# A two-layer mixture of experts: from every expert on every token to tiles of rows sorted by expert

### Which function is being tuned?

```python
x = L0_attn_tokens                                   # (32, 256, 128)
x = x + attn0(layernorm(x))                          # 16 heads of 64, softclamped
x = x + ffn0(layernorm(x))
#   ffn0: X = X + attention with 4 heads of 32;  nx = rmsnorm(X)
#         topw, topi = top_k(softmax(nx @ Wr.T + bias), 2);  topw = softmax(topw)
#         shared = swiglu(nx, sW1, sW2, sW3)                      # on every token
#         h  = silu(einsum('td,efd->etf', nx, eW1)) * einsum('td,efd->etf', nx, eW3)   # F = 128
#         eo = einsum('etf,edf->etd', h, eW2)
#         return X + shared + einsum('te,etd->td', combine, eo)   # combine: zero but for the two chosen
x = x + attn1(layernorm(x))                          # one head of 128
x = x + ffn1(layernorm(x))
#   ffn1: weights, ids = top_k(x @ Wr.T, 2);  weights = softmax(weights)
#         h = einsum('nc,efc->nef', x, W1);  act = h[..., :256] * silu(h[..., 256:])   # F = 256
#         out = einsum('nef,ecf,ne->nc', act, W2, router_weights)
```

### What does the change do?

The shared expert stays as a dense step (`s_up`, `s_down`). For the other eight, each unit computes per token and choice a row number in a DRAM table (expert x 2048 + rank, ranks by a matmul with a triangular matrix), and GpSimd scatters the normed rows there, 128 rows per indirect DMA. Four units make a group. After a group's last scatter the counts per expert become a list of 23 tiles of 256 rows (the largest number that can be needed); for each tile GpSimd fetches the expert's weights and the rows by index, TensorE transposes the rows and computes the expert, and the result goes to another DRAM table. Per token the two result rows are gathered back and added, scaled, into `xg`. The tiles and the second layer of a group are spread over the passes of the next group; those of the last group run after the last pass. At the start the expert weights are split and stored to DRAM and the row tables are filled with zeros. `xs_rows[k]` has 22,272 rows of 512 bytes for each layer.

```diff
-ORDER = """ ... a_scores:3 a_values:1 m_up:0,1 a_scores:4 m_top_c:0 m_down:0,0 m_up:0,2 ... """
+GROUPS = (4, 4, 4, 4)
+SLOTS = 256
+HALVES = SLOTS // P
+TILES = [n * 2 * N // SLOTS + E0 - 1 for n in GROUPS]
+Q2 = """
+    ... m_turn_x:0 a_values:0 m_router:0 m_top_a:0 s_up m_top_b:0
+    a_scores:3 a_values:1 m_rank:0 a_scores:4 m_top_c:0 a_values:2 s_down m_scatter:0 a_scores:5 a_values:3 |
+    a_scores:6 | a_values:4 | a_scores:7 | ...
+"""                                # | : a slot for steps of the group before
+def tile_steps(g, k):
+    n, cost = TILES[g], (0.6, 0.9, 0.6) if k == 0 else (0.6, 1.5, 1.0)
+    out = [([("x_load", (TILE_OF[g, k, 0],)), ("w_load", (TILE_OF[g, k, 0],)), ("x_load", (TILE_OF[g, k, 1],))], 0.3)]
+    for j in range(n + 1):
+        if j < n:
+            out.append(([("t_turn", (TILE_OF[g, k, j],))], cost[0]))
+        if j + 2 < n:
+            out.append(([("x_load", (TILE_OF[g, k, j + 2],))], 0.1))
+        if j:
+            out.append(([("t_down", (TILE_OF[g, k, j - 1],))], cost[2]))
+        if j + 1 < n:
+            out.append(([("w_load", (TILE_OF[g, k, j + 1],))], 0.1))
+        if j < n:
+            out.append(([("t_up", (TILE_OF[g, k, j],))], cost[1]))
+    return [[step] for step in out]
+def group_steps(g):
+    units = range(FIRST_UNIT[g], FIRST_UNIT[g] + GROUPS[g])
+    out = [[([("m_totals", (g, 0))], 1.0)]] + tile_steps(g, 0)
+    out.append([([("m_gather", (units[0], 0))], 1.0)])
+    for n in units:
+        block = [([("m_combine", (n, 0))], 1.2)]
+        if n + 1 in units:
+            block.append(([("m_gather", (n + 1, 0))], 0.2))
+        block += [([step_of(text, n)], 1.1) for text in L_STEPS.split()]
+        out.append(block)
+    out += [[([("m_totals", (g, 1))], 1.0)]] + tile_steps(g, 1)
+    ...
@@ gpsimd
+            def m_scatter(i, k):
+                ...
+                for n in range(2):
+                    for t in range(T):
+                        pool.indirect_dma_start(
+                            out=xs_rows[k], out_offset=bass.IndirectOffsetOnAxis(ap=placed[:, k, n, t:t + 1], axis=0),
+                            in_=xm[:, k, t, :], in_offset=None).then_inc(m.scattered.sem, 16)
+            def w_load(q):
+                ...
+                if q >= 2:
+                    pool.wait_ge(t_y.sem, t_y.at(q - 2, 1))
+                pool.indirect_dma_start(
+                    out=WT[:, q % 2, 0:5 * D * (k + 1)], out_offset=None, in_=wt[k],
+                    in_offset=bass.IndirectOffsetOnAxis(ap=w_index[:, k, j:j + 1], axis=0)).then_inc(t_w[q % 2], 16)
+            def x_load(q):
+                ...
+                if j == 0:
+                    pool.wait_ge(m.indexed.sem, m.indexed.at(g, 1))
+                    pool.wait_ge(m.scattered.sem, m.scattered.at(FIRST_UNIT[g] + GROUPS[g], 0))
+                if q >= 3:
+                    pool.wait_ge(t_turned.sem, t_turned.at(q - 3, 1))
+                pool.indirect_dma_start(out=xs_in[:, q % 3, :], ..., in_=xs_rows[k]..., ...).then_inc(t_x[q % 3], 16)
+            def m_gather(i, k):
+                ...
+                for n in range(2):
+                    for t in range(T):
+                        pool.indirect_dma_start(out=y_in[:, i % 2, n, t, :], ..., in_=y_rows[k], ...)
@@ tensor
-            def m_up(i, k, s):
-                ...
-                w_T(bank(B_TWO), m.gate_col(s)).then_inc(m.gate_psum.sem, 1)
-                ...
-                w_T(bank(B_TWO + 1), m.value_col(s)).then_inc(m.value_psum.sem, 1)
+            def t_part(q, dst, col):
+                width = 2 * D * PARTS[WHICH[q][1]]
+                hi = WT[:, q % 2, col:col + D].bitcast(F32R)
+                lo = WT[:, q % 2, width + col:width + col + D].bitcast(F32R)
+                return split_mm(dst, tTh[:, q % 2, :], tTl[:, q % 2, :], hi, lo, True)
+            def t_up(q):
+                parts = PARTS[WHICH[q][1]]
+                pe.wait_ge(t_w[q % 2], 16 * (q // 2 + 1))
+                pe.wait_ge(t_xl.sem, t_xl.at(q, 1))
+                wait_drained(B_TWO)
+                for j in range(parts):
+                    last = t_part(q, bank(B_TWO)[:, j * SLOTS:(j + 1) * SLOTS], j * D)
+                ...
+            def t_turn(q):
+                pe.wait_ge(t_x[q % 3], 16 * (q // 3 + 1))
+                wait_drained(B_ONE)
+                for c in range(HALVES):
+                    last = pe.transpose(bank(B_ONE)[:, c * P:c * P + P], xs_in[:, q % 3, c * D:c * D + D], ident[:, :])
+                ...
@@ vector
+            def m_combine(i, k):
+                dve.wait_ge(m.gathered[i % 2], 16 * 2 * T * (i // 2 + 1))
+                for n in range(2):
+                    for t in range(T):
+                        row = xg[:, i % LIVE, t, :]
+                        last = dve.scalar_tensor_tensor(row, y_in[:, i % 2, n, t, :], share[:, k, i % LIVE, n, t:t + 1], row,
+                                                        ALU.mult, ALU.add)
+                ...
```

More of the change, by code:

```diff
@@ L75, in pieces @@
     return [(a + k * step, a + (k + 1) * step, vector) for k in range(count)]
-PIECES = (pieces(C_QK, C_FQ, V_NW, 3) + pieces(C_FQ, C_F1, V_G1, 1) + pieces(C_F1, C_LQ, V_G2, 2)
-          + pieces(C_LQ, C_L1, None, 1) + pieces(C_L1, C_RSPLIT, None, 4))
+PIECES = (pieces(C_QK, C_FQ, V_NW, 3) + pieces(C_FQ, C_S1, V_G1, 1) + pieces(C_S1, C_LQ, V_G2, 1)
+          + pieces(C_LQ, C_SPLIT, None, 1))
+EXPERTS = pieces(C_E0, C_E1, V_G2, 2) + pieces(C_E1, C_INPUT, None, 4)
 A_PIECES = 3
-ORDER = """
+GROUPS = (4, 4, 4, 4)
+FIRST_UNIT = [sum(GROUPS[:g]) for g in range(len(GROUPS))]
+GROUP_OF = [g for g, n in enumerate(GROUPS) for _ in range(n)]
+SLOTS = 256
+HALVES = SLOTS // P
+TILES = [n * 2 * N // SLOTS + E0 - 1 for n in GROUPS]
+MOST_TILES = max(TILES)
+PER_EXPERT = max(GROUPS) * N
+LIVE = max(a + b for a, b in zip(GROUPS, GROUPS[1:]))
+PARTS = (1, J1)
+TILE_OF = {}
+for g_ in range(len(GROUPS)):
+    for k_ in range(2):
+        for j_ in range(TILES[g_]):
+            TILE_OF[g_, k_, j_] = len(TILE_OF)
+WHICH = list(TILE_OF)
+Q1 = """
     a_qk:0,0,0 a_qk:0,0,1 f_turn_x a_qk:0,1,0 f_project f_scores:0 f_scores:1 a_scale:0,0,0 a_qk:0,1,1
@@ L120 @@
[L120 to L133, removed]
-    return out
@@ new lines, with step_of @@
+"""
+L_STEPS = """
+    l_norm l_turn_x l_project l_scores:0 l_scores:1 l_theta:0 l_exp:0 l_theta:1 l_turn:0 l_exp:1 l_values:0
+    l_turn:1 l_values:1 l_turn_out l_out l_norm2 m_turn_x:1 m_router:1 m_top_a:1 m_top_b:1 m_rank:1 m_top_c:1
+    m_scatter:1
+"""
+NORM_STEPS = ("b_norm", "f_norm", "l_norm", "l_norm2")
+def step_of(text, unit):
+    name, _, args = text.rstrip("+").partition(":")
+    return name, (unit, *(int(a) for a in args.split(",") if a))
+def tile_steps(g, k):
[13 more added lines that the diff above has]
+    return [[step] for step in out]
@@ new lines, in group_steps @@
+def group_steps(g):
[9 more added lines that the diff above has]
+    out += [[([("m_totals", (g, 1))], 1.0)]] + tile_steps(g, 1)
+    out.append([([("m_gather", (units[0], 1))], 1.0)])
+    for n in units:
+        if n + 1 in units:
+            out.append([([("m_gather", (n + 1, 1))], 0.2)])
+        out.append([([("m_combine", (n, 1))], 1.2)])
+    return out
@@ new lines, in cost_of, with shares, one_pass @@
+def cost_of(block):
+    return sum(cost for _, cost in block)
+def shares(blocks, count):
+    total, out, done = sum(map(cost_of, blocks)), [[] for _ in range(count)], 0.0
+    for block in blocks:
+        out[min(count - 1, int((done + cost_of(block) / 2) / total * count))].extend(block)
+        done += cost_of(block)
+    return out
+def one_pass(n, units, beside):
+    order = []
+    texts = " ".join((Q1, Q2, Q3, Q4)).split()
+    slots, total = sum(len(t) for t in texts if t.startswith("|")), sum(cost for _, cost in beside)
+    seen, done, at = 0, 0.0, 0
+    for text in texts:
+        if text.startswith("|"):
+            seen += len(text)
+            while at < len(beside) and (done + beside[at][1] / 2) * slots <= total * seen:
+                order += beside[at][0]
+                done += beside[at][1]
+                at += 1
+            continue
+        of_a = text.startswith("a_")
+        unit = (n if of_a else n - 1) + text.endswith("+")
+        if 0 <= unit < units:
+            order.append(step_of(text, unit))
+            if n == 0 and text == "a_qk:0,0,0":
+                order.append(("weights", (2,)))
+            if n == 0 and text.startswith("a_values"):
+                order.append(("weights", (int(text[9:]) + A_PIECES,)))
+    assert at == len(beside)
+    return order
@@ new lines, in whole_order @@
+def whole_order(units):
+    order = [("weights", (0,)), ("a_norm", (0, 0)), ("a_centre", (0, 0)), ("a_turn", (0, 0)), ("weights", (1,))]
+    passes = [[] for _ in range(units)]
+    for g in range(len(GROUPS) - 1):
+        first = FIRST_UNIT[g + 1]
+        for n, part in enumerate(shares(group_steps(g), GROUPS[g + 1])):
```

(213 more changed lines are left out.)

490 lines of the change are left out of this document (298 added, 192 removed).

### What does the profiler show before the change?

The page is one execution under the profiler, slowest core; times in us unless marked ns, Lnnn a source line. Parts: engine busy times, 40 slices in busy tenths (PEclk is TensorE's granted clock), DMA queues, the critical chain, the costliest instruction groups (busy, mean ns, idle before and its releaser), DMA issues.

```text
span 3296.6 us, 49966 instructions
## 1 busy us (share of the span) xinstructions
PE 2966.7 (90%) x19680; PEld 2514.3 (76%) x19680; DVE 2169.4 (66%) x5623; ACT 1461.4 (44%) x2305; POOL 489.2 (15%) x246
## 2 busy tenths in 40 slices
PE   5899999999999999999998999989899998999977
PEld 4677777877777877777877778877777877777765
DVE  4467676676767667676676766667676676767655
ACT  3445454444544344354444544355454354445322
POOL 1211111011111011111011111011111011111000
PEclk8899899898999999899999999999999899999968
DMA  2000000000000000000000000000000000000000
GB/s 96 4 1 2 6 3 6 2 1 6 3 6 3 3 4 2 6 3 6 2 2 6 2 6 3 2 4 3 6 3 6 1 3 6 3 6 1 2 3 4
DMA packets 19400, 19.22 MB, mean 6 GB/s; under 512 B 1120, under 2 KB 17888, under 8 KB 19040
## 3 DMA queue, kind: packets, MB, share of 16 engines
q1 hardware_dynamic: 19168, 16.03, 1.5%
HBM read 11.84 MB, written 4.19 MB: 5 GB/s over the span
## 4 chain that ended last, share of the span: by engine, by line
PE 77%; DVE 10%; ACT 8%; issue 2%; POOL 2%; DMA 0%; SPq 0%; POOLq 0%; DVEq 0%; ACTq 0%
PE PS L480 26%; PE PS L560 14%; PE PS L738 11%; PE PS L546 5%; PE PS L532 5%; PE PS L645 4%; PE PS L580 4%; POOL prs L457 2%; PE PS L570 2%; PE PS L622 2%; PE PS L631 2%; DVE ss L944 1%; ACT arena L821 1%; ACT pT L772 1%; ACT arena L768 1%
## 5 line engine op out<-in xcount | busy, mean ns | idle before, releaser
L891 ACT ACTIVATE arena<-PS 128x512 f32<-128x512 f32 x400 | 238.5, 596 | 662.6 <-PE PS L480 662.2
L560 PEld LDWEIGHTS PS<-vx,pT 128*128 128x128 f32 x4096 | 493.2, 193 | 40.0 <-issue 20.5
L560 PE MATMUL PS<-vx,pT 128*128 128x65 f32 x4096 | 497.6, 275 | 4.8 <-DVE arena L966 3.3
L738 PE MATMUL PS<-WF,arena 128*128 128x128 f32 x3200 | 414.4, 279 | 3.3 <-DVE xr L1180 1.7
L452 POOL TENSOR_TENSOR rn<-ss,half_neg 128x16 f32<-128x16 f32 x128 | 375.3, 2950 | 277.3 <-DVE ss L945 277.3
L738 PEld LDWEIGHTS PS<-WF,arena 128*128 128x128 f32 x3200 | 384.3, 192 | 41.8 <-issue 29.2
L480 PE MATMUL PS<-xTh,WH 128*128 128x512 f32 x864 | 384.7, 445 | 26.1 <-DVE xTh L990 19.9
L1159 DVE SCALAR_TENSOR_TENSOR arena<-arena,PS 128x512 f32<-128x512 f32 x400 | 275.1, 688 | 200.7 <-ACT arena L891 197.5
L457 POOL TENSOR_TENSOR prs<-parg,half_neg 128x8 f32<-128x8 f32 (+1 forms) x64 | 74.6, 1166 | 2090.2 <-DVE parg L1047 969.8
L798 ACT ACTIVATE pT<-PS 128x1024 f32<-128x1024 f32 x256 | 258.4, 1021 | 278.0 <-PE PS L546 276.8
L1180 DVE SCALAR_TENSOR_TENSOR xr<-PS,comb,xr 128x128 f32<-128x128 f32 x1024 | 287.6, 343 | 109.3 <-PE PS L738 108.6
(11 more groups left out here) (150 smaller groups left out, 4595.4 us busy)
## 6 DMA issues: line engine op xcount, KB each, us to landing
xin<-in_x SPq DMA_DIRECT2D x32, 128.0 KB, 2.1
out_x<-xr SPq DMA_DIRECT2D x16, 256.0 KB, 2.3
arena<-in_wr SPq DMA_DIRECT2D x7, 512.0 KB, 6.3
WF<-in_wf SPq DMA_DIRECT2D x1, 2240.0 KB, 14.5
arena<-in_wr SPq DMA_DIRECT2D x2, 578.0 KB, 7.3
arena<-in_wr SPq DMA_DIRECT2D x1, 196.0 KB, 7.7
arena<-in_wr SPq DMA_DIRECT2D x1, 144.0 KB, 6.2
VEC<-in_vec SPq DMA_DIRECT2D x1, 128.0 KB, 3.3
```

The lines of the kernel that those rows point to most:

```text
L560: last = pe.matmul(bank(A_OUT)[:, c0:c0 + DH + 1], pT[:, g % 3, e, kc, qc * P:qc * P + P], vx[:, kc, 2 * j + e, :], start=(kc == 0), stop= ...
L738: last = pe.matmul(bank(B_ONE)[:, t * P:t * P + P], hid[:, s % 4, t * P:t * P + P], WF[:, m.down_col(s):m.down_col(s) + D], start=(j == 0) ...
L891: act.activation(th[:, s % 2, :], bank(B_TWO), ACT.Tanh, scale=0.5).then_inc(m.th_ready.sem, 1)
```

### How fast was the old version?

| | before |
|---|---|
| median of three runs | 3300.08 us (3298.72 to 3314.1) |
| the profiled execution | 3298.42 us, span 3296.6 us |
| TensorE matmul busy | 2966.7 us (90%) |
| VectorE busy | 2169.4 us (66%) |
| ScalarE busy | 1461.4 us (44%) |
| GpSimd busy | 489.2 us (15%) |
| granted TensorE clock, mean | 0.948 |
| DMA traffic | 19.22 MB, 6 GB/s on average |
| chain that ended last | TensorE 77%, VectorE 10%, ScalarE 8%, issue 2%, GpSimd 2% |

### What happened to the run time?

The kernel now needs 29.4% more time.

The changed kernel takes 4274.74 us (median of four runs, 4265.07 to 4286.59) against 3303.89 us before: 1.2935 times as long (95% interval 1.2888 to 1.2983). The prediction was 3060 us, and faster.

What follows compares the result with a forecast made beforehand. TensorE was taken to set the pace. Passes of 4 x 120 + 12 x 165 = 2460 us, some 20 us of zeroing and 600 us for the end made about 3080 us, shaded to 3060 us, between 2850 and 3300.

Steps and rivals of the forecast that it cites:

- 56 us of specialist matmuls: In a steady pass of 195 us, TensorE's up products (33 us) and down projections (about 23 us) of the specialists.
- 26 us of tiles: TensorE work returning in each unit's pass: 20 us for the tiles and about 6 us of transposes.
- 120 us for passes without tiles: The first four passes, carrying neither tiles nor the second layer, were to take about 120 us each.
- 600 us for the end: After the last unit's attention, tiles and second layers with no attention beside them: 600 us instead of 177.
- so a pass with tiles beside it should fall to about 165 us: Twelve passes with tiles beside attention: from about 195 us to about 165 us each, as specialist work is cut.
- The rival in the prediction: GpSimd issues about 55 indirect transfers a pass in order; at 3 us each, 195 us a pass, 3450 us; slower: 0.19.
- the spacing of the old steady passes: TensorE's work was priced with consecutive 512-column matmuls starting 0.23 us apart.
- 290 were said: In the end, the two sets of 23 tiles, estimated at 5.5 and 7 us a tile, take 290 us.
- 75 were said: In the end, the first half of the last unit takes 75 us.
- 190 + 45: In the end, four second layers in a row (about 48 us each) take 190 us, gathers and index chains 45 us.
- The 20 us that it gave the zeroing of the rows: At the start, zeroing 23 MB of rows takes some 20 us.

### Why was the prediction wrong?

The prediction took 56 us of specialist matmuls out of a pass of 195 us that TensorE bound, put 26 us of tiles back, and expected 165 us a pass and 120 us for passes without tiles; it expected 600 us for the end and 3060 us in all. The step that failed is "so a pass with tiles beside it should fall to about 165 us", and with it the 120 us for a pass without tiles. Twelve passes with tiles took 2947 us, 246 us each, where 1980 us were expected; the start and the passes before them took 707 us where 500 were expected. That is nearly the whole miss: the last unit's attention ended at 3654 us where 2480 were expected.

The main cause: the dense specialist matmuls were not only TensorE's work, they were also what it did while the chains of attention and of the second layer went through the other engines. Taking them away left the chains, and the new steps brought chains of their own, all on engines that work in order. TensorE stands still 72 us in a pass with tiles, against 16 before. The prediction priced the new steps by TensorE's time for them and not by the time that they hold it.

The trace of before had a row that says so. Its first pass has neither a mixture nor a second layer beside the attention, and took 156 us, TensorE busy for 129 of them:

```profile
49.00:205.00 156.00, 129.06 (x816) 108.81 (x812) 73.95 (x149) 73.07 (x107) 27.41 (x13) 0.84 0.02 6
```

So both mixtures and the second layer together added 42 us to make the 198 us of a steady pass, and taking 56 us of them out could not give 56 back. The passes without tiles of the changed kernel took the same 157 us, not 120.

The work itself was sized about right. Scaled by the granted clock (178 x 0.78 / 0.96, an estimate), TensorE's work in a pass with tiles is 145 us at the old spacing; the prediction's 165 us less 16 us of standing still are 149. What it left out is 56 us more of standing still and about 33 us that the lower clock adds. By steps, the 86 us from 165 to 251 are about 37 for the pass without tiles, 34 for the tiles (5.75 pairs a pass at 10.4 us are 60, where 26 were said) and 15 for the second layers.

- The tiles. With 44 pairs of tiles left out the kernel took 458 us less: 10.4 us a pair, where TensorE's work is 4.6. With the order of a tile's steps changed, so that products stand between transposes and down projection, and a third buffer for the weights, the time fell by 188 us to 4086.7 us; TensorE's wait for VectorE's split fell from 236 to 48 us, and its wait for fetched rows rose from 88 to 196.
- GpSimd's queue. The rival in the prediction named it and asked for 3 us a transfer. Each took 1.26 us, 0.95 of work and 0.30 of issue, and the 880 of them fit beside the head norms: GpSimd is busy 31%. What costs is the place in the queue: a 1 us power for the second layer's norm stood behind up to sixteen transfers, 20 us, and TensorE stood too. With the transfers issued behind the power the kernel took 4063.2 us, 211 us less, 160 of them in eleven passes with tiles (2757 to 2597 us), though half of TensorE's wait for the norms stayed (191 of 372 us). The two changes together gave 389 us, so they are separate costs. The remedy leaves 3886.1 us, still 18% over before.
- The clock. The prediction put TensorE's work at the spacing of the old steady passes, whose granted clock was 0.96; the passes with tiles were granted 0.78, so that TensorE's busy time in a pass did not fall (178 us against 182) although its work did. It costs time by itself: 240 us of unused matmuls put into the waits before the second layer's norm made the kernel 36 us faster (4239.1 us, clock 0.810) although they left up to 14.7 us of the long waits unfilled, and 39 unused matmuls ahead of short waits shortened the passes without tiles from 157 to 147 us. The Trainium skill, Perfetto Trace Analysis, section Matmul Optimizations, says it so: "The matmul engine dynamically scales power based on utilization, so it's important that matmuls execute back-to-back in batches." The trace agrees: behind an 18.77 us wait the 512-column matmuls start 0.43 us apart at a granted clock of 0.50, against 0.23 in the old steady pass (0.99), which are the levels of 1.2 and 2.4 GHz.
- The size of the end. 620 us against 177 before is 443 of the 971 us by which the kernel is slower. The prediction had this term, 600 us, and came near it in part by luck: the 46 tiles took 240 us where 290 were said, the last unit's first half 73 where 75 were said, but second layers, index chains and gathers 307 where 190 + 45 were said. The 20 us that it gave the zeroing of the rows came from no row; unit 1's second norm came 27 us later than before.

Two explanations that the runs do not bear out: a DMA bound (the engines are 14% busy in the passes with tiles; TensorE's waits for fetched rows and weights are 125 us in all) and a full GpSimd (busy 31%). Single landings do hold up chains: VectorE, too, stood 143 us for gathered rows, in 17 waits of up to 15 us; gathering earlier was not tried. The landing times are those of small transfers: the Trainium skill, DMA: Bandwidth & Descriptors, section Anatomy of one DMA, fits 2.0 us plus the bytes at 436 GB/s for a transfer issued by GpSimd, an estimate of 2.15 us for 64 KB; the scatters and gathers landed in 2.2 and 2.5 us (medians). The fetches of rows and weights took longer, 3.5 and 4.5 us.

What stays open: how the time of a pass without tiles divides between waits and clock. By the scaling above its 158 us (mean of three) are 115 us of work, 18 us of lower clock and 25 us of standing still; about 10 us came back with fill in one half of the pass, and the other half was not tried. What the order of a tile's steps gained without the third buffer was not tried either, nor a smaller last group, which would shorten the end and add tiles.

### What carries over to other kernels?

Before taking work off the engine that sets the pace, ask what it was covering: if the work stood between dependent steps of other chains, its removal is worth the work only where something else fills those places. A stretch of the old trace that runs without that work, as the first pass here, shows what will be left. Price a new step by the time from its first input to its last output on engines that work in order, not by its time on the busiest one; leaving out half of the steps measures it. Where one engine both issues transfers and computes small values that others wait for, put the small values ahead of the transfers in its order.

### What did the hardware show that was not expected?

Adding matmuls made the kernel faster twice: 185 us more of TensorE busy time went with 36 us less in all, and a half pass of 64 us became 57 us with 39 more matmuls, its granted clock going from 0.81 to 1.00. An indirect transfer held GpSimd for 0.95 to 0.98 us on average whatever its rows were, 512 bytes (the gathers, 953 ns) or a table row of expert weights (978 ns), so its cost in the queue is one of number and not of bytes.
